# The order of the first constants, and the scan's first rows loaded during stage one

## The edit

- The input projection's weights leave the early constants and get a semaphore of their own, which TensorE waits for before the first input projection. The other six are loaded in another order.
- Batch 1 is asked for once batch 0 has landed; the late constants once batch 1 has landed.
- The mask and the two diagonal matrices of `D_skip` are made by GpSimd during stage one. The other small arrays of the scan's set-up are made by VectorE behind the first log scan. ScalarE's table for the scan is loaded by name at the scan's start.
- The rows of heads 0 and 1 are loaded in stage one: for batches 0 to 11 on SyncE's queue, for batches 12 to 15 on ScalarE's queue behind its last work. `bc_head` has semaphores of its own. Heads 2 to 15 are loaded behind the fence as before. Stage one's scratch starts 544 words later, so that the rows find room.

The DMA issues of the kernel before give the sizes: a batch is 496 KB (patches and text), the patch projection's weights 384 KB, the mean matrix 64 KB, the input projection's weights 256 KB, the vectors 24.5 KB, the other early constants together under 8 KB, the late constants 939 KB.

```diff
+EARLY_ROWS = 12
...
-        m = Scratch()
+        m = Scratch(B * T + 2 * B * HEAD)
...
-        EARLY = [(vec[:, :], vecs), (tokw_s, tokw), (tokr_s, tok_rows), (tokc_s, tok_cols), (meanm[:, :], mean_c),
-                 (inw_s[:, :], inw), (convw_s[:, :], convw)]
+        EARLY = [(tokw_s, tokw), (tokr_s, tok_rows), (tokc_s, tok_cols), (meanm[:, :], mean_c), (vec[:, :], vecs),
+                 (convw_s[:, :], convw)]
...
+        def head_rows(eng, lo, hi):
+
+            for s in range(2):
+                eng.wait_ge(head_kept[s], 8 * hi)
+            n, tokens = ROWS[0][1], slice(lo * HEAD, hi * HEAD)
+            for a, rows in enumerate((s_rowB, s_rowC)):
+                eng.dma_start(rows[:, 0:n * B * HEAD].rearrange("p (n c) -> p n c", n=n)[:, :, tokens],
+                              bc_head[a * NS:a * NS + n].rearrange("n b t -> n (b t)")[:, tokens].partition_broadcast(
+                                  P)).then_inc(rows_in[0], 16)
...
                 if b >= 2:
                     sp.wait_ge(tok_mm, b - 1)
+                elif b == 1:
+                    sp.wait_ge(batch_in[0], 32)
...
-                sp.dma_start(bc_head[:, b, :], bcf[s][:, 0:HEAD]).then_inc(bc_kept[s], 16)
+                sp.dma_start(bc_head[:, b, :], bcf[s][:, 0:HEAD]).then_inc(head_kept[s], 16)
...
+                if i == B + 5:
+                    sp.wait_ge(h_saved, 16)
+                    head_rows(sp, 0, EARLY_ROWS)
...
+                if isinstance(b, int) and b == 0:
+                    pe.wait_ge(inw_in, 16)
...
             for dst, src in EARLY:
                 act.dma_start(dst, src).then_inc(consts_in, 16)
+            act.dma_start(inw_s[:, :], inw).then_inc(inw_in, 16)
...
+            act.wait_ge(h_saved, 16)
+            head_rows(act, EARLY_ROWS, B)
...
         def start_pool(pool):
+            pool.wait_ge(batch_in[1], 32)
             for dst, src in LATE:
                 pool.dma_start(dst, src).then_inc(late_in, 16)
+            nc.gpsimd.memset(s_mask, 1.0).then_inc(s_ready, 1)
...
+            for h in range(NH):
+                nc.gpsimd.tensor_scalar(s_skipD[h], ident[:, :], vec[:, V_D + h:V_D + h + 1], None,
+                                        ALU.mult).then_inc(s_ready, 1)
...
-        ROWS = [(0, 1), (1, 2), (2, 4), (4, 8), (8, 16)]
+        ROWS = [(0, 2), (2, 4), (4, 8), (8, 16)]
...
             sp.wait_ge(stage_done[0], 4)
-            for s in range(2):
-                sp.wait_ge(bc_kept[s], 24 * B)
             n = B * HEAD
-            for i, (lo, hi) in enumerate(ROWS):
+            for i in range(1, len(ROWS)):
+                lo, hi = ROWS[i]
...
         def scan_act(act):
+            nc.scalar.preload_act_table_set("exp_and_others")
             act.wait_ge(h_saved, 16)
...
             X = tiles()
-            act.wait_ge(s_set, 6)
             gate(X[0])
             log_tail(X[0])
+            act.wait_ge(s_set, 4)
...
         def scan_dve(dve):
             dve.wait_ge(h_saved, 16)
-            nc.vector.memset(s_mask, 1.0).then_inc(s_set, 1)
...
-            for h in range(NH):
-                nc.vector.tensor_scalar(s_skipD[h], ident[:, :], vec[:, V_D + h:V_D + h + 1], None,
-                                        ALU.mult).then_inc(s_set, 1)
-            dve.wait_ge(s_set, 10)
+            dve.wait_ge(s_ready, 2)
+
+            def prepare():
...
             clip(X[0])
             log_sum(X[0])
+            prepare()
```

More of the change, by code:

```diff
@@ L281, in build_program @@
         (consts_in, late_in, tok_mm, tok_ev, in_mm, in_ev, conv_tap, conv_ok, c_exp, c_log, c_sig, x_ok, pads_ok,
-         nvec_ok, negA_exp, negA_ok, h_saved) = (
+         nvec_ok, negA_exp, negA_ok, h_saved, inw_in) = (
             sem(n) for n in ("consts_in", "late_in", "tok_mm", "tok_ev", "in_mm", "in_ev", "conv_tap", "conv_ok",
                              "c_exp", "c_log", "c_sig", "x_ok", "pads_ok", "nvec_ok", "negA_exp", "negA_ok",
-                             "h_saved"))
+                             "h_saved", "inw_in"))
         batch_in = [sem(f"batch_in{s}") for s in range(2)]
-        m = Scratch()
+        m = Scratch(B * T + 2 * B * HEAD)
         pat = [view(first, i * KT * TI, KT, TI) for i in range(2)]
@@ L309, in build_program @@
         bc_kept = [sem(f"bc_kept{s}") for s in range(2)]
+        head_kept = [sem(f"head_kept{s}") for s in range(2)]
         dt_kept = sem("dt_kept")
@@ L390, in rows @@
                 if not (isinstance(b, int) and b < 2):
-                    act.wait_ge(bc_kept[s], b * 24 - s * 24)
+                    act.wait_ge(head_kept[s], b * 8 - s * 8)
+                    act.wait_ge(bc_kept[s], b * 16 - s * 16)
                 nc.scalar.activation(bcf[s], bank[1][0:32, 0:T], ACT.Identity, bias=xph[:, :],
@@ L598, in start_pool @@
         def start_pool(pool):
+            pool.wait_ge(batch_in[1], 32)
             for dst, src in LATE:
                 pool.dma_start(dst, src).then_inc(late_in, 16)
+            nc.gpsimd.memset(s_mask, 1.0).then_inc(s_ready, 1)
+            pool.wait_ge(s_ready, 1)
+            nc.gpsimd.memset(s_mask[:, 0:B * NH * HEAD].rearrange("p (s t) -> p s t", t=HEAD)[:, :, 0:1], 0.0).then_inc(
+                s_ready, 1)
+            pool.wait_ge(consts_in, 16 * len(EARLY))
+            pool.wait_ge(late_in, 16 * len(LATE))
+            for h in range(NH):
+                nc.gpsimd.tensor_scalar(s_skipD[h], ident[:, :], vec[:, V_D + h:V_D + h + 1], None,
+                                        ALU.mult).then_inc(s_ready, 1)
         m = Scratch(0)
         s_rowB, s_rowC = m.two(PAIRS // 2 * B * HEAD)
+        s_w = m.two(QUAD * SEG)
         s_mask = m.take(QUAD * SEG)
-        s_w = [m.take(QUAD * SEG) for _ in range(4)]
+        s_w += m.two(QUAD * SEG)
         s_hot = m.take(P)
@@ L635, in build_program @@
                                            "htail", "wpad", "ysum", "added", "picked")}
-        rows_in = [sem(f"scan_rows{i}") for i in range(5)]
+        rows_in = [sem(f"scan_rows{i}") for i in range(4)]
         first_in = [sem(f"scan_first{g}") for g in range(B // QUAD)]
         packed = [sem(f"scan_packed{g}") for g in range(B // QUAD)]
-        (s_set, s_masked, s_apad, s_flag, s_flagged, s_base, s_list, s_listed, s_tabbed, s_mine_in, s_skip) = (
+        (s_set, s_masked, s_apad, s_flag, s_flagged, s_base, s_list, s_listed, s_tabbed, s_mine_in, s_skip,
+         s_ready) = (
             sem(n) for n in ("scan_set", "scan_mask", "scan_apad", "scan_flag", "scan_flagged", "scan_base", "scan_list",
-                             "scan_listed", "scan_tabbed", "scan_mine", "scan_skip"))
-        ROWS = [(0, 1), (1, 2), (2, 4), (4, 8), (8, 16)]
+                             "scan_listed", "scan_tabbed", "scan_mine", "scan_skip",
+                             "scan_ready"))
+        ROWS = [(0, 2), (2, 4), (4, 8), (8, 16)]
         K_FIRST, K_LOOP = NS, NS + B // 2 + B // QUAD
@@ L799, in first_rows @@
                         "j t -> (j t)").partition_broadcast(P)).then_inc(first_in[g], 16)
+            for s in range(2):
+                sp.wait_ge(bc_kept[s], 16 * B)
+                sp.wait_ge(head_kept[s], 8 * B)
             until(sp, "src", NS // 2)
@@ L805, in scan_sync @@
             until(sp, "htail", NS)
-            sp.wait_ge(s_set, 6)
+            sp.wait_ge(s_set, 4)
             sp.dma_start(carry_tab.rearrange("(p j) w -> p (j w)", p=P), s_carry.rearrange(
@@ L830, in add_head @@
                 if x.k == 0:
-                    pe.wait_ge(s_set, 10)
+                    pe.wait_ge(s_ready, 4)
                     for h in range(NH):
@@ L1000, in scan_dve @@
             dve.wait_ge(h_saved, 16)
-            nc.vector.memset(s_mask, 1.0).then_inc(s_set, 1)
[L1002 to L1012, removed]
-            for h in range(NH):
-                nc.vector.tensor_scalar(s_skipD[h], ident[:, :], vec[:, V_D + h:V_D + h + 1], None,
-                                        ALU.mult).then_inc(s_set, 1)
-            dve.wait_ge(s_set, 10)
+            dve.wait_ge(s_ready, 2)
+            def prepare():
+                nc.vector.memset(X[0].flat(psA).rearrange("p (s t) -> p s t", t=HEAD)[:, :, 0:1], 0.0).then_inc(
+                    s_set, 1)
+                nc.vector.memset(s_ones, 1.0).then_inc(s_set, 1)
+                nc.vector.memset(s_tab[:, PAIRS + 2:PAIRS + 3], 1.0).then_inc(s_set, 1)
+                nc.vector.tensor_copy(s_carry[:, :, :, 2 * B], negA[:, :, :].rearrange("p h n -> p n h")).then_inc(
+                    s_set, 1)
+                nc.vector.tensor_copy(s_tab[:, PAIRS + 1:PAIRS + 2], lane[:, 0:1]).then_inc(s_set, 1)
+                dve.wait_ge(s_set, 5)
+                nc.vector.tensor_scalar(tri[:, :], lowx[:, :], s_tab[:, PAIRS + 1:PAIRS + 2], None, ALU.is_gt).then_inc(
+                    s_set, 1)
+                dve.wait_ge(s_set, 6)
             def clip(x, mine=None, filled=None):
@@ L1177, in source_head @@
             def source_head(x):
```

(3 more changed lines are left out.)

## The program it belongs to

```python
h = concat([cls, patches @ W.T + b]) + pos_emb ; h = concat([h, txt])      # 16 x 272 x 128
# layer one, on layernorm(h):
x_, z = split(x @ in_w.T + in_b)                     # 256 channels each
x_ = silu(causal_conv4(x_) + conv_b)
B_s, C_s, d = split(x_ @ xp_w.T + xp_b)              # 16, 16, 256
dt = softplus(d @ dt_w.T + dt_b)
dA = exp(dt[..., None] * -exp(A_log));  dB = dt[..., None] * B_s
s = exp(cumsum(log(clip(dA, 1e-6))));   hs = s * cumsum(dB * x_ / (s + 1e-8))
y = sum(hs * C_s, axis=-1) + D_skip * x_
h = h + layernorm(y * silu(z) @ out_w.T + out_b + x) * ln_g + ln_b
# layer two, on layernorm(h): softmax over tokens, top 1024 tokens of each of 8 experts,
# gelu MLP 128 -> 512 -> 128, scatter-add; h = h + that
```

## Baseline

| | |
|---|---|
| median of 3 runs | 708.0 us (705.47 to 712.17) |
| the profiled execution's own time | 705.94 us |
| its span in the trace | 704.2 us |
| mean granted TensorE clock | 0.849 of full speed |
| busy share of the span | TensorE 70%, VectorE 63%, ScalarE 48%, GpSimd 43% |
| chain that ended last | issue 20%, GpSimd 19%, TensorE 18%, VectorE 17%, ScalarE 15%, DMA 7% |

### Its profile

The page is one execution under the profiler, slowest core; times in us unless marked ns, Lnnn a source line. Parts: engine busy times, 40 slices in busy tenths (PEclk is TensorE's granted clock), DMA queues, the critical chain, the costliest instruction groups (busy, mean ns, idle before and its releaser), DMA issues.

```text
span 704.2 us, 7798 instructions
## 1 busy us (share of the span) xinstructions
PE 494.4 (70%) x1968; PEld 319.7 (45%) x1969; DVE 445.2 (63%) x1023; ACT 335.9 (48%) x678; POOL 302.7 (43%) x245
## 2 busy tenths in 40 slices
PE   3998888563255436677879985556898788787781
PEld 2765565331122212222356753334565555655660
DVE  0479999987899998999357774566444333343111
ACT  0689999963344323354489983220332222222130
POOL 4000000000655545776233321122588887878875
PEclk9999999976555556999999997556999999999896
DMA  5413443625603032463000005632133232332332
GB/s 166 143 53 91 122 121 94 219 64 140 237 0 120 0 149 92 148 238 127 1 1 1 0 1 221 144 90 84 40 39 47 44 39 46 43 43 45 41 39 26
DMA packets 45696, 59.16 MB, mean 84 GB/s; under 512 B 10166, under 2 KB 38508, under 8 KB 44892
## 3 DMA queue, kind: packets, MB, share of 16 engines
q1 hardware_dynamic: 27552, 39.86, 17.3%
q0 software_dynamic: 12976, 17.99, 12.7%
q10 hardware_dynamic: 5132, 0.89, 0.7%
HBM read 38.25 MB, written 20.47 MB: 83 GB/s over the span
## 4 chain that ended last, share of the span: by engine, by line
issue 20%; POOL 19%; PE 18%; DVE 17%; ACT 15%; DMA 7%; ACTq 1%; SPq 1%; DVEq 0%; PEldq 0%; PEld 0%; POOLq 0%
POOL out L1699 9%; POOL work L1689 5%; DVE work L1056 4%; PE psum L1738 3%; DMA work<-x_rows,work 2%; DMA out<-work 2%; PE psum L1669 2%; DVE psum L1032 2%; DVE xs L1619 2%; PE psum L508 1%; ACT psum L904 1%; PE psum L350 1%; PE psum L246 1%; ACT xs L546 1%; POOL work L1195 1%
## 5 line engine op out<-in xcount | busy, mean ns | idle before, releaser
L1699 POOL DMA_INDIRECT out<-xs,work x64 | 100.7, 1574 | 27.3 <-issue 18.9
L1181 POOL TENSOR_TENSOR work<-dtx,work 128x544 f32<-128x544 f32 x16 | 20.3, 1266 | 171.7 <-DMA work<-bc_head 171.7
L1776 ACT ACTIVATE xs<-psum,vec 128x512 f32<-128x512 f32 x64 | 44.0, 687 | 103.0 <-PE psum L1728 101.4
L1676 DVE TENSOR_SCALAR_CACHE_REDUCE work<-psum,first 128x272 f32<-128x272 f32 x64 | 32.0, 500 | 87.1 <-PE psum L1669 87.1
L1689 POOL DMA_INDIRECT work<-x_rows,work x64 | 62.2, 972 | 30.4 <-issue 15.5
L1738 PEld LDWEIGHTS psum<-dt,xs 128*128 128x128 f32 x512 | 68.7, 210 | 3.3 <-issue 0.5
L1738 PE MATMUL psum<-dt,xs 128*128 128x128 f32 x512 | 68.6, 293 | 0.1
L837 PE MATMUL psum<-work,ident 128*128 128x272 f32 x64 | 34.9, 701 | 42.1 <-POOL work L1202 42.1
L910 ACT ACTIVATE psum<-first,vec 128x544 f32<-128x544 f32 (+1 forms) x28 | 24.9, 888 | 81.2 <-DVE first L1042 81.2
L1728 PE MATMUL psum<-work,dt 128*128 128x512 f32 x128 | 59.8, 593 | 0.8 <-DVE work L1679 0.8
L1669 PE MATMUL psum<-first,work 128*128 128x273 f32 x128 | 42.2, 425 | 10.4 <-DVE work L1659 9.2
(11 more groups left out here) (234 smaller groups left out, 1129.8 us busy)
## 6 DMA issues: line engine op xcount, KB each, us to landing
first<-patches_in SPq DMA_DIRECT2D x16, 432.0 KB, 3.4
dt<-w_in SPq DMA_DIRECT2D x2, 2048.0 KB, 10.1
dt_tab<-dt SPq DMA_DIRECT2D x16, 255.0 KB, 3.2
dt_tab<-dtx SPq DMA_DIRECT2D x16, 255.0 KB, 3.8
work<-bc_tab SPq DMA_DIRECT2D x8, 510.0 KB, 6.7
h_save<-work SPq DMA_DIRECT2D x1, 2176.0 KB, 8.0
work<-bc_head SPq DMA_DIRECT2D x2, 1088.0 KB, 10.6
work<-h_save SPq DMA_DIRECT2D x1, 2176.0 KB, 8.6
```

The costliest lines, as they stand in the source:

```text
L1699: pool.indirect_dma_start(out, bass.IndirectOffsetOnAxis(ap=idx[:, i:i + 1], axis=0), oute[u % 2][:, j, :], None, compute_op=ALU.add).then ...
L1776: nc.scalar.activation(hid[u % 2][:, f, :], bank[f][:, 0:UNIT], ACT.Gelu, bias=vec[:, V_B1 + u // 2 * FT + f:V_B1 + u // 2 * FT + f + 1]). ...
```

## Expected

Two waits, for the early constants at the start and at the scan's entry, were taken to bound the kernel where the change acts: 4.5 + 4.2 = 8.7 us off 708.0 gives 699.3, predicted as 699.5 us, 80% range 694 to 704.5.

## On the chip

Run time went down by 1.0%.

The changed kernel takes 702.33 us (median of 20 runs, 698.04 to 709.16), the kernel before in the same rounds 712.23 us (704.75 to 718.62). The ratio is 0.990 with a 95% interval of 0.9876 to 0.9924: faster by 7.1 us (5.4 to 8.8 us of 712.2). It is smaller than the 9.9 us between the two medians because it leaves out the executions that took over 1.5% longer than the quickest of their kernel, four of the kernel before and one of the changed kernel. The profiled execution of after has a span of 698.8 us, 5.4 us under the 704.2 us of before. Its mean granted clock is 0.845.

A forecast was written before the change was run, and what follows sets the result against it.

The forecast's parts named there:

- the two waits: At the start and between stage one and scan: every engine stands still; shortening them gives 4.5 + 4.2 = 8.7 us.
- The start, said to give 4.5 us: Kernel start: 1.0 MB ahead of the rest instead of 2.7 MB brings the first matmul 4.5 us sooner.
- The estimate of 7.3 us for the first matmul: Kernel start: 2.9 us of transfer at about 350 GB/s, plus issue and landing, puts the first matmul at about 7.3 us.
- Stage one then runs as before, only shifted: Stage one, between the two waits: runs unchanged, only shifted by the earlier start.
- The scan's entry, said to give 4.2 us: Between the stages: rows ready, clip at once, table load hidden; first gated product about 174.1 instead of 178.28 us, 4.2 us less.
- every engine stands still in this wait: Scan's entry, as at the start: claimed that all engines stand still during the wait; no separate size.
- Nothing given back later: After the scan's entry: the whole 8.7 us is taken off 708.0 us, with no later loss in the sum.
- The way to a slower kernel: New row loads crawl beside table stores, heads 2 and 3 stall GpSimd, start gains nothing: about 710 us; slower by over 1%: 0.04.
- The chance of 0.62 for more than 1%: Whole kernel: faster by over 1% given 0.62, within 1% 0.34, slower by over 1% 0.04.

The follow-up runs named there:

- the start's half alone: Kernel before with only the new order of the constants, batch 1 and late constants held back, scan as before: 705.12 us, ratio 0.9937.
- the scan's half alone: Changed kernel with the start put back (rows of heads 0 and 1 in stage one, set-up moved, table by name): 706.86 us, ratio 0.9943 to the kernel before.
- the changed kernel's second profile: Changed kernel run once more with no edit, in the repeats against the kernel before: 704.55 us, ratio 0.9929.

## Looking back

### Why the prediction was right about the two waits and wrong about stage one between them

**The cause of the measured outcome.** The kernel is 7.1 us faster (ratio 0.990, interval 5.4 to 8.8 us; medians of all runs 712.23 and 702.33 us). Two waits were shortened: the one for the first constants, which moved the first matmul from 11.82 to 6.30 us, and the one at the scan's entry, where the time from the last step-size product to the first gated product fell from 8.7 to 5.5 us. Each half was run by itself: with the start's half alone the kernel was 0.63% faster (705.12 against 710.38 us), with the scan's half alone 0.57% (706.86 us), together 1.20% against 1.00% for the whole, which agrees within the intervals. The two waits add up to 8.7 us at their places. In the two pairs of executions that were traced 2.6 and 3.3 us of that were lost inside stage one, where matmuls took nearly twice their time, and the ends of the kernels lie 5.4 and 5.1 us apart. Over all runs what is missing is smaller, 8.7 less 7.1, that is 1.6 us, and since the interval reaches 8.8 us it could be nothing.

**The start, said to give 4.5 us: right in kind, too small.** It gave 5.5 us. Asking for less first was the point: 1.26 MB had been moved up to 6 us, where 2.7 MB were moved before the first matmul ran. The estimate of 7.3 us for the first matmul took 2.9 us for the transfer and so 4.4 us for issue and landing; the latter was about 1 us too much. Which of the three, the new order, batch 1 held back or the late constants held back, gave how much was not run.

**"Stage one then runs as before, only shifted": this step failed.** The lead was 5.5 us at the first matmul, 4.9 us at the 16th patch projection and 2.2 us at the last product in one pair of executions; in a second pair 5.6, 2.8 and 3.0 us. Both losses are matmuls that take nearly twice their time.

At the start the first projections take 3.25 us instead of 1.74, in one batch or in two or three, whichever way the execution goes. In the changed kernel's second profile two slow batches more than in the first put the fifth projection 4.4 us later. The granted clock reads 1.00 there, so that the clock is the reason is argued from the durations and not shown.

In the last third TensorE has gaps, the patch projections being over. The granted clock fell to 0.57 from 120 to 124 us, after a stretch in which TensorE was busy for 1.28 of 4 us, and eight matmuls took 3.28 us instead of 2.00; VectorE's next step-size work then waited 1.14 us, and the lead at its products fell from 4.9 to 3.2 us. A second fall, from 134 us, took the next 1.0 us. So the loss in the last third is TensorE at half clock. The kernel before has such falls as well, at other places, and has them in some executions in the scan too: one near 320 us cost 1.7 us in the run with the scan's half alone.

With matmuls added whose result nobody reads, the clock stayed at 1.00 from 120 to 124 us and the lead over the kernel before with the same additional work was 5.0 us at the 14th batch instead of 2.2; the changed kernel took 697.94 us (4 runs) with this additional work. One profile cannot show that the added matmuls prevent a fall, since the falls differ between executions: with the start's half alone the clock fell to 0.72 although TensorE had been busy for 2.90 of the 4 us before. The medians, 697.94 us with them against 702.33 us without, speak for it, though they come from different rounds. That an earlier start makes the clock fall more often is not shown: the kernel before compared with itself lost 3.8 us up to the same product between two executions (169.60 and 173.39 us). A small part of the loss, 0.5 us, was a wait of TensorE for the text rows of the fourth batch at 18.96 us, while the late constants were in transfer.

The Trainium skill, "TensorE: Matmul & The Clock Gate", section "What's actually happening", says that the array starts at the lower of two clocks, reaches the upper one after sustained work, and that this point varies from run to run, since it isn't tied to the kernel's start. The durations here agree in kind: in the changed kernel the slow batches end at 10.3 us in one execution and at 21.8 us in another. That is a far wider spread than the half microsecond either way that the Trainium skill gives there. In the last third the clock of the windows agrees with the two levels, 1.00 and 0.50.

**The scan's entry, said to give 4.2 us: too large by 1.0 us.** It gave 3.1 to 3.2 us (5.35 less 2.20, 6.18 less 2.96). The prediction took the rows to be there at the fence, the point where all engines have ended stage one. Their second part, which needs the last batch and was asked for at 164.90 us, released GpSimd only at 171.53 us, 3.3 us after the fence and beside the step-size tables' stores. The first gated product followed at 172.93 us. ScalarE's gate was done at 171.43 us, so about 1.5 us went to the rows; the rest of the path was about 0.5 us shorter than estimated, since the small arrays that stay were made beside the gate. That the set-up, clip, log scan and table load were worth as much as the rows was seen rightly: before, the gate ended at 177.36 us and GpSimd at 178.18 us. The rows alone, without the set-up moved and the table loaded earlier, could have given 0.8 us at most. This follows from the trace of before; it was not run by itself. That every engine stands still in this wait, as the prediction said, was only half so: before, VectorE worked on set-up, clip and log scan from 170.78 to 175.14 us and then waited 3.14 us.

**Nothing given back later, which the sum takes for granted: right in one pair of executions, nearly so in the other.** The lead at the first gated product was 5.35 us and 5.4 us at the end; in the second pair it went from 6.2 to 5.1 us. The row loads in stage one cost it nothing: with the scan's half alone its last product came at 169.46 us against 169.60. The way to a slower kernel, in which head 2 stalls GpSimd, came half true: GpSimd waited 3.65 us until 177.66 us, but its gated product was only due at 181.03 us.

**The number.** 8.7 us less than 708.0 us were forecast, 699.3 us, given as 699.5; measured were 702.33 us, and 7.1 us less by the ratio. That the range of 694 to 704.5 us holds the time is partly luck: its base was the median of three runs, 708.0 us, and 20 runs of the kernel before gave 712.23. The sum had no term for TensorE's clock. The chance of 0.62 for more than 1% was too high, for the interval (0.8 to 1.2% faster) lies on both sides of 1%: a sum of 1.2% with two terms that could only be eaten into bears no more than about one half.

### What to carry to other kernels

At a start where everything waits for the first load, count the bytes asked for before the first instruction that needs them, and ask for the rest behind them; the gain at that point can be estimated from the DMA's rates (here 4.5 us, measured 5.5). When a wait is removed, list what ran hidden under it (set-up, clip, table load), for that becomes the new path, and ask when the last piece of the moved load can be asked for, not only where most of it lies. A lead won early is not a lead at the end if the stage behind it is bound by TensorE at a clock that falls in its gaps: compare several executions point by point before one trace is believed.

### What the runs showed of the hardware that was not expected

- The same code has one to three slow patch projections at the start (3.0 to 3.25 us each instead of 1.74). Over eight executions of six kernels with the same first matmuls the counts were 1, 2, 1, 1 with the old start and 1, 3, 2, 1 with the new one. The clock shown for the start is 1.00 all the same (0 to 10, 10 to 20 us); only the durations tell of it. That it is the clock is therefore not shown.
- Additional matmuls did not make a kernel slower and perhaps faster: 697.94 us with six more rounds of them (4 runs), against 702.33 and 704.55 us (two groups of runs, in other rounds) without. The kernel before gained no more from them (ratio 0.9952) than it differed from itself (0.9959).
- A fall of TensorE's clock cost time in the scan as well: at 0.66 from 320 to 325 us two matmuls took 1.91 us instead of 1.02, and the last gated product came 1.7 us later. Of the two profiled executions of each kernel, one shows a last gated product as late as that.
- The fraction of the rows that went last and small, two loads of 68 KB with pieces of 272 bytes, took 5.6 us from issue to landing beside the stores; loads of three times the size took 5.2 us.
